# Output row mixed on VectorE, and the second layer norm's mean folded into a centred feed-forward weight

## What was changed

GpSimd no longer makes `o`, and ScalarE no longer multiplies `dif` by `beta`: VectorE makes `o` from `dif`, `beta` and the aggregated row, with one operation for each of the two tiles, between the reciprocal `rn` and the low part of `xm`. The sum of variance and epsilon (`ve`) goes from GpSimd to VectorE. The negated mean (`nm`) and the shift (`sh`) are gone: `xm` is `x1` times `rs` alone, without the mean taken off. In place of that, setup subtracts from every row of the feed-forward weight its own mean over the inputs, so that a constant added to a row of `x1` doesn't reach the product.

```diff
 # setup, VectorE
+                nc.vector.tensor_reduce(ffn_mean[:], ffn_nat[:], AX_X, ALU.add).then_inc(ffn_centred, 1)
+                dve.wait_ge(ffn_centred, 1)
+                nc.vector.tensor_scalar(ffn_less[:], ffn_mean[:], -1.0 / D, None, ALU.mult).then_inc(ffn_centred, 1)
+                dve.wait_ge(ffn_centred, 2)
+                for o in range(DC):
+                    nc.vector.tensor_scalar(ffn_mid[:, o, :], ffn_nat[:, o, :], ffn_less[:, o:o + 1], None,
+                                            ALU.add).then_inc(ffn_centred, 1)
 # setup, TensorE
+                pe.wait_ge(ffn_centred, 2 + DC)
...
-                                                 ffn_nat[:, o, i * P:(i + 1) * P], K.ident[:])
+                                                 ffn_mid[:, o, i * P:(i + 1) * P], K.ident[:])
 # combine, GpSimd
                         st.ahead(1).wait_free(pool, S["gs"], HT, slots=8)
+                        st.ahead(1).wait_free(pool, S["o"], slots=8)
                         gather(st.ahead(1))
                     if d.valid():
-                        d.wait(pool, S["mv"], HT)
-                        nc.gpsimd.tensor_scalar(ve[d.s][:], mv[d.s][:, :, 1], EPS, None, ALU.add).then_inc(S["ve"], 1)
-                        nc.gpsimd.tensor_scalar(nm[d.s][:], mv[d.s][:, :, 0], -1.0, None, ALU.mult).then_inc(S["nm"], 1)
                         d.wait(pool, S["ve"])
                         d.wait_free(pool, S["xm"], HT)
                         nc.gpsimd.tensor_tensor(rs[d.s][:], ve[d.s][:], K.neg_half[:, 0:HT], ALU.pow
                                                 ).then_inc(S["rs"], 1)
-
-                        d.wait(pool, S["nm"])
-                        d.wait(pool, S["rs"])
-                        nc.gpsimd.tensor_tensor(sh[d.s][:], nm[d.s][:], rs[d.s][:], ALU.mult).then_inc(S["sh"], 1)
...
-                    if a.valid():
-                        a.wait(pool, S["db"], HT)
-                        a.wait_free(pool, S["O"])
-                        nc.gpsimd.tensor_tensor(o[a.s][:], dif[a.s][:], ax[a.slot(8)][:, :, 0, :], ALU.add
-                                                ).then_inc(S["o"], 1)
 # combine, VectorE
                         nc.vector.tensor_reduce(nrm[a.s][:], pk[a.s][:].rearrange("p t (h d) -> p t h d", h=MH),
                                                 AX_X, ALU.add).then_inc(S["nrm"], 1)
+                    if d.valid():
+                        d.wait(dve, S["mv"], HT)
+                        d.wait_free(dve, S["rs"])
+                        nc.vector.tensor_scalar(ve[d.s][:], mv[d.s][:, :, 1], EPS, None, ALU.add).then_inc(S["ve"], 1)
+                    if a.valid():
                         a.wait(dve, S["ge"])
...
                         nc.vector.reciprocal(rn[a.s][:], nrm[a.s][:]).then_inc(S["rn"], 1)
+                        a.wait(dve, S["beta"])
+                        a.wait(dve, S["dif"])
+                        a.wait_free(dve, S["O"])
+                        for n in range(HT):
+                            ins = nc.vector.scalar_tensor_tensor(
+                                out=o[a.s][:, n, :], in0=dif[a.s][:, n, :], scalar=beta[a.s][:, n:n + 1],
+                                in1=ax[a.slot(8)][:, n, 0, :], op0=ALU.mult, op1=ALU.add)
+                        ins.then_inc(S["o"], 1)
 # combine, ScalarE
                         d.wait(act, S["rs"])
-                        d.wait(act, S["sh"])
                         d.wait_free(act, S["M"])
                         for n in range(HT):
-                            nc.scalar.activation(xm[d.s][:, n, :], x1[d.slot(4)][:, n, :], ACT.Identity,
-                                                 scale=rs[d.s][:, n:n + 1], bias=sh[d.s][:, n:n + 1]
-                                                 ).then_inc(S["xm"], 1)
-                    c = st.back(2)
-                    if c.valid():
-                        c.wait(act, S["beta"])
-                        c.wait(act, S["dif"])
-                        for n in range(HT):
-                            nc.scalar.activation(dif[c.s][:, n, :], dif[c.s][:, n, :], ACT.Copy,
-                                                 scale=beta[c.s][:, n:n + 1]).then_inc(S["db"], 1)
+                            nc.scalar.activation(xm[d.s][:, n, :], x1[d.slot(4)][:, n, :], ACT.Copy,
+                                                 scale=rs[d.s][:, n:n + 1]).then_inc(S["xm"], 1)
```

More of the change, by code:

```diff
@@ L240, in setup @@
         ffn_nat = t.sb("ffn_nat", [P, DC, D])
+        ffn_mean = t.sb("ffn_mean", [P, DC])
+        ffn_less = t.sb("ffn_less", [P, DC])
+        ffn_mid = t.sb("ffn_mid", [P, DC, D])
         weT = t.sb("weT", [R, C])
@@ L276, in setup @@
         vec, dst_ready, rows_ready, parts = t.sems("setup_vec", "dst_ready", "rows_ready", "bias_parts")
-        sel_set, split, fills_set, edge_set, fills_out, n2m_copied = t.sems(
-            "sel_set", "weights_split", "fills_set", "edge_set", "fills_out", "n2m_copied")
+        sel_set, split, fills_set, edge_set, fills_out, n2m_copied, ffn_centred = t.sems(
+            "sel_set", "weights_split", "fills_set", "edge_set", "fills_out", "n2m_copied", "ffn_centred")
         loads = [
@@ L1282, in combine @@
         x1 = [t.sb(f"cb_x1{s}", [P, HT, D]) for s in range(4)]
-        bn, mv, ve, sh = two("bn", [P, HT, 6]), two("mv", [P, HT, 2]), two("ve", [P, HT]), two("sh", [P, HT])
-        nm = two("nm", [P, HT])
+        bn, mv, ve = two("bn", [P, HT, 6]), two("mv", [P, HT, 2]), two("ve", [P, HT])
         rs, xm, y = two("rs", [P, HT]), two("xm", [P, HT, D]), two("y", [P, HT, D])
@@ L1295, in combine @@
         edge_in, y_out = t.slots("cb_edge_in", 4), t.slots("cb_y_out")
-        names = ("mr xn T Th Tl q ex phi pk nrm nre rn qn N Nc Nh Nl gs ge gb beta dif db o O Oc Oh Ol F x1 bn mv ve nm rs sh "
+        names = ("mr xn T Th Tl q ex phi pk nrm nre rn qn N Nc Nh Nl gs ge gb beta dif o O Oc Oh Ol F x1 bn mv ve rs "
                  "xm M Mh Ml Y y").split()
@@ L1348, in body @@
                 def body(st):
-                    a, b, d = st.back(2), st.back(3), st.back(5)
+                    b, d = st.back(3), st.back(5)
                     if st.static and st.j == 0:
@@ L1437, in body @@
                         d.wait_free(dve, S["ve"])
-                        d.wait_free(dve, S["nm"])
                         dve.wait_ge(S["bn"], (d.j + 1) * HT).then_inc(K.dve_waits, 1)
@@ L1453, in body @@
                         a.wait(dve, S["gb"])
-                        a.wait_free(dve, S["db"], HT)
                         nc.vector.reciprocal(beta[a.s][:], ge[a.s][:]).then_inc(S["beta"], 1)
```

## What the kernel has to compute

```python
xn = _layernorm(x)                          # 50000 rows of 256
# graph part, per row: out = aggregated messages (128), x_r = skip projection (128)
beta = sigmoid(concat([out, x_r, out - x_r]) @ Wbeta.T)
out = beta * x_r + (1.0 - beta) * out       # the output row
x = x + out @ W_m2n.T + linear_attention(xn)
x = x + _layernorm(x) @ ffn_weight.T + ffn_bias    # second layer norm
# _layernorm(x) = (x - mean) / sqrt(var + 1e-5)
```

## Where the time went without the edit

| what | value |
|---|---|
| time, median of 3 runs | 4263.02 us (4246.84 to 4264.27) |
| profiled execution: its time, its span | 4249.86 us, 4248.1 us |
| busy over the span | PE 79%, DVE 68%, ACT 47%, POOL 63% |
| stretch 2900 to 3300 us (combine), busy | PE 378.86, DVE 345.14, ACT 309.71, POOL 355.07 us |
| granted TensorE clock in that stretch | 1.00 |
| share of DMA in that stretch | 0.35 |
| chain that ended last | POOL 20%, issue 14%, PE 1% of the span |

### Its profile

One profiled execution on the slowest core, in us unless ns is written; L12 is line 12 of the kernel. 1 busy time (PEld: TensorE's weight loads), 2 busy tenths in 40 slices (PEclk: granted clock), 3 DMA queues, 4 the chain that ended last, 5 costly groups with the idle time before them and its releaser, 6 DMA issues. The chain is left out here.

```text
span 4248.1 us, 84525 instructions
## 1 busy us (share of the span) xinstructions
PE 3367.4 (79%) x20933; PEld 2843.6 (67%) x20933; DVE 2886.0 (68%) x7476; ACT 1986.5 (47%) x4420; POOL 2681.5 (63%) x3464
## 2 busy tenths in 40 slices
PE   4777888477666767667765599799999999999998
PEld 3445555356566656656654355688888988988898
DVE  5556677455455555544557667688888888888887
ACT  3444455222222222222221134577777777777776
POOL 4555666455455555554551133588888888888887
PEclk8989999788788888888887555799999999999999
DMA  5999999634343333333331499433333333333332
GB/s 143 188 186 188 218 227 240 167 110 124 105 122 114 114 113 112 115 112 111 114 114 42 100 180 190 115 100 101 102 98 103 98 103 97 103 101 100 102 98 75
DMA packets 581272, 535.67 MB, mean 126 GB/s; under 512 B 122820, under 2 KB 480476, under 8 KB 581024
## 3 DMA queue, kind: packets, MB, share of 16 engines
q1 hardware_dynamic: 524772, 432.02, 41.0%
q0 software_dynamic: 56448, 103.06, 9.6%
HBM read 326.83 MB, written 208.03 MB: 126 GB/s over the span
## 5 line engine op out<-in xcount | busy, mean ns | idle before, releaser
L737 POOL DMA_INDIRECT at_kv<-kv_tab,at_idx x392 | 399.7, 1020 | 564.6 <-DVE at_idx L760 462.1
L919 ACT ACTIVATE at_ex<-at_z,minus_one 128x512 f32<-128x512 f32 x196 | 141.7, 723 | 939.1 <-DVE at_z L778 806.9
L179 PE MATMUL at_psK<-mixk_high,at_xnT_low 128*128 128x256 f32 x784 | 272.1, 347 | 360.9 <-DVE at_z L778 339.9
L1343 POOL DMA_INDIRECT cb_ax<-run_tab,cb_last_edge x392 | 434.1, 1107 | 110.8 <-issue 90.7
L743 POOL DMA_INDIRECT at_qd<-q_tab,at_idx x392 | 378.2, 965 | 119.5 <-issue 116.8
L888 PE MATMUL at_acc<-at_xn,at_phi 128*128 128x257 f32 x1568 | 427.8, 417 | 20.2 <-issue 19.9
L179 PEld LDWEIGHTS at_psK<-mixk_high,at_xnT_low 128*128 128x128 f32 x784 | 172.4, 220 | 403.1 <-DVE at_z L778 363.3
L778 DVE TENSOR_TENSOR at_z<-at_psK,b_k 128x512 f32<-128x512 f32 x196 | 135.2, 690 | 398.0 <-remote 315.1
L550 DVE TENSOR_TENSOR pj_pr<-pj_psP,b_kvqs 128x512 f32<-128x512 f32 x392 | 243.2, 682 | 219.7 <-DMA skip_tab<-pj_pr 212.8
L888 PEld LDWEIGHTS at_acc<-at_xn,at_phi 128*128 128x128 f32 x1568 | 322.1, 216 | 74.2 <-issue 29.7
L1604 ACT ACTIVATE cb_xm<-cb_x,cb_sh,cb_rs 128x256 f32<-128x256 f32 x392 | 214.6, 595 | 329.9 <-POOL cb_rs L1361 287.2
(11 more groups left out here) (264 smaller groups left out, 12135.2 us busy)
## 6 DMA issues: line engine op xcount, KB each, us to landing
pj_x<-in_x_dram SPq DMA_DIRECT2D x98, 512.0 KB
kv_tab<-pj_pr SPq DMA_DIRECT2D x98, 512.0 KB
at_x<-in_x_dram SPq DMA_DIRECT2D x98, 512.0 KB
cb_x<-in_x_dram SPq DMA_DIRECT2D x196, 256.0 KB
out_dram<-cb_y SPq DMA_DIRECT2D x196, 256.0 KB, 2.0
q_tab<-pj_pr SPq DMA_DIRECT2D x98, 256.0 KB
skip_tab<-pj_pr SPq DMA_DIRECT2D x98, 256.0 KB
vj_tab<-at_vj SPq DMA_DIRECT2D x98, 256.0 KB
```

The lines of the kernel that those rows point to most:

```text
L179: nc.tensor.matmul(out, lhs.low[cols], rhs.high[row], start=start, stop=False)
L737: nc.gpsimd.indirect_dma_start(out=kv[st.slot(6)][:, n, :], out_offset=None, in_=K.kv_tab[:, :], in_offset=bass.IndirectOffsetOnAxis(ap=id ...
L1343: nc.gpsimd.indirect_dma_start(out=ax[st.slot(8)][:, n, 0, :], out_offset=None, in_=K.run_tab[:, :], in_offset=bass.IndirectOffsetOnAxis(a ...
```

## Expected

GpSimd was taken to set the pace, then TensorE at 7.39 us a step or VectorE nearly the same. Ending TensorE's 0.42 us wait over 196 steps saves 82 us, setup costs some 2 us: 4175 us, between 4135 and 4220.

## Timing with the edit

The kernel now needs 1.5% more time.

The changed kernel takes 4325.99 us (median of 10 runs, 4309.54 to 4347.05), the kernel before 4258.48 us (4246.84 to 4276.71) on the same chips. The ratio is 1.0149, with a 95% interval of 1.0122 to 1.0176: it is slower by 1.5%.

A forecast was written before the change was run, and what follows sets the result against it.

The forecast's parts named there:

- GpSimd set the pace, and relieving it ends TensorE's wait for `o`: GpSimd in combine loses 1.39 us of a step; TensorE's wait for `o`, 0.42 us a step, ends.
- VectorE's wait for the high part of `xnT` shrinks: In combine, VectorE's longest wait, 0.85 us a step, for ScalarE's high part of `xnT`, should shrink.
- TensorE paces next, with VectorE nearly the same: In combine, the new pace is TensorE's 7.39 us a step, or VectorE's, 7.2 to 7.4 us.
- the price of `o` on VectorE, 0.28 us for each operation: In combine, 0.28 us for 128 columns, estimated from 689 ns for 512 and 414 for 256; 0.55 us for two.
- The case named as the strongest way to a slower kernel: VectorE's waits, 1.07 us a step, stay and 0.7 us is added: 8.45 us, 4390 us; chance of slower 0.06.

The follow-up runs named there:

- The layer-norm part alone: From the changed kernel, `o` goes back to GpSimd and its scaling to ScalarE; `ve` stays on VectorE, `nm` and `sh` gone: 4155.96 us.

## Afterwards

### Why the prediction was wrong

The main cause: in 190 of the 196 steps, VectorE's second operation of `o`, which reads two tensors from SBUF, is held until GpSimd's subtraction for the low part of `qnT`, which also reads SBUF, is done. It takes 1.39 us in place of 0.34. The 1.05 us put VectorE at 8.18 us a step, busy without a break, where it would have needed 7.13 without them; a step took 7.81 before. Two runs show it. With `ve` moved behind `o` and nothing else changed, the kernel took 4149.34 us, against 4325.99 for the change; the kernel before took 4268.02 us in the rounds with that run, and 4258.48 in those with the change. With the order kept and one operand of `o` read from PSUM, it took 4138.00 us, though the second `o` still ran beside the subtraction.

The steps of the prediction, one by one:

- **GpSimd set the pace, and relieving it ends TensorE's wait for `o`: right.** In the changed kernel TensorE's transposes of `o` wait for nothing (0.0 us idle, 54.0 before), and GpSimd idles 2.3 us a step for `ve`.
- **VectorE's wait for the high part of `xnT` shrinks: right, and further than said.** It went from 108.4 us over 128 steps to 0.0 in the changed kernel.
- **TensorE paces next, with VectorE nearly the same: right without the collision, but the gain was put too low.** The forecast took TensorE's busy time, 7.39 us a step, as its floor, and the end of its wait as worth 0.42 us. Four kernels without the collision (`ve` moved behind `o`, an operand of `o` read from PSUM, and each half of the change alone) all ran at 7.19 us a step, with TensorE busy 400.00 of 400 us, so 0.62 us went; with `o` on it and no collision, VectorE was busy for 396 to 398 of 400 us. Records of matmuls overlap (0.28 us long, about 0.12 us apart in the kernel before), so the last record ahead of a wait counts as busy beyond the engine's pace, and busy time divided by steps isn't a floor; that is worked out from the records and wasn't tried by a run. The wait of the weight loads at the same place, 84.4 us over 128 steps or 0.66 us each, came nearer (waits of the kernel before, 3000 to 4000 us):

```profile
PEld cb_psO L1523 <- POOL cb_o L1385: 84.4, 128, 1.3
```

  The layer-norm part alone took 4155.96 us and `o` on VectorE alone 4151.96 us: each by itself already reaches TensorE's limit, within the forecast's 4135 to 4220.
- **The step that failed: the price of `o` on VectorE, 0.28 us for each operation, worked out from the shape of others.** The first measured 0.26 us and the second 1.39. The price by shape was sound; what was left out is what GpSimd does at that moment. The row that served as a measure (689 ns on 512 columns) is of an operation with one operand in PSUM, which can't show this. The other (414 ns on 256, the gate, which multiplies `ax` by `gate_w`) does read two tensors from SBUF, but it nearly always ran beside GpSimd's gathers and not beside one of its subtractions. Given the same place and moment but one operand in PSUM, the second `o` took 0.34 us beside GpSimd's subtraction. The trace of the kernel before already held a sign, which the mean over 3000 to 4000 us hides: of its 392 gates one took 1409 ns, and no other more than 482. It is the only one that overlaps a subtraction of GpSimd, that for `dif`.

```profile
L1400 DVE CUSTOM_DVE_ANT_0 cb_gp<-cb_ax,gate_w x392: 394/413/1409, 2694.8 to 4209.1; 128x256 f32<-128x256 f32 x196
```

```profile
2695.11 1.41 DVE L1400 CUSTOM_DVE_ANT_0 cb_gp<-cb_ax,gate_w 128x256 f32<-128x256 f32 x1
...
2695.49 0.73 POOL L1380 TENSOR_TENSOR cb_dif<-cb_ax 128x256 f32<-128x256 f32 x1
```

- **The case named as the strongest way to a slower kernel, waits that stay with the new work added to them: not what happened.** VectorE's waits all went; the loss is in an instruction that got longer. (Its sum, too, is off: a step of 7.81 us with 0.7 added makes 8.51, not 8.45.)

Why the two meet step after step and not by chance: GpSimd, no longer the slowest, waits for VectorE's `ve`. From there the distances are fixed: `rs` begins 0.51 us after `ve` and the subtraction 0.73 us after that, at 3604.59 us, and the second `o` comes 1.31 us after `ve`, at 3604.66. So the layer-norm half places the collision, and the `o` half supplies the operation that suffers. With `o` moved alone, the subtraction came 1.06 us after `o`, and the longest of 392 operations took 352 ns.

The Trainium skill states this rule on its page "SBUF — State Buffer", sections "Who interferes with whom" and "SBUF: two separate sides": an instruction of VectorE with two inputs in SBUF contends with an instruction of GpSimd that reads SBUF, and whichever comes second is blocked for the whole of the first. By that rule the second `o` was to end just after 3605.90 us; the trace has 3606.05 and agrees, as does the run with one input in PSUM. The slow gate of the kernel before agrees in its length (it ends at 2696.52 us, behind `dif` at 2696.22), but by the records it began 0.38 us ahead of `dif`, so the order isn't shown there. For an instruction of GpSimd on two elements a partition the runs don't show such a block, as told below.

### What to carry to other kernels

When work moves to an engine, price it by its operands' places as well as its shape: an operation of VectorE with two tensors in SBUF has to be held against the instructions of GpSimd that run at that moment, and a price from a row with an operand in PSUM, or from one that ran beside gathers alone, doesn't cover it. When a change makes one engine wait for another, the two are locked in phase from that wait on, so add up from there who meets whom; here moving one tiny instruction behind another turned 1.5% slower into 2.9% faster. And a mean that doesn't fit its shape is to be split into its shortest and longest before anything else; a longest far off the middle, as in the gate before the change, is worth a look even where the mean fits.

### What the runs showed of the hardware that wasn't expected

- The stall shows as a longer instruction (1392 ns against 247) with 0.0 us of idle time before it and no releaser; no view of waits names it.
- Two inputs in SBUF aren't held by everything that GpSimd does. The gate, which also reads two tensors from SBUF, ran at 414 ns in the kernel before, nearly always beside GpSimd's indirect gathers. In the kernel after, its second operation took 0.40 us (from 3603.99 us) in the middle of GpSimd's `rs` (3603.86 to 3604.60), which reads two tensors of two elements a partition from SBUF, and none of the 382 gates that so overlapped `rs` took over 0.43; and with `o` moved alone, the pair of `o` took 0.52 us (to 3600.44) while `rs` ran from 3600.23 to 3601.03. Whether that is due to the few elements of `rs`, or to a record longer than its reading (the profile's spans of GpSimd are rough), wasn't tried.
- Small operations of VectorE overlap: an operation of `o` without a collision takes 252 to 352 ns by its record, and the pair occupies 0.43 us from its start to the start of the next instruction (3604.98 to 3605.41 with `ve` behind it).
